# Last layer of a four-layer transformer kernel: memory order of knots and clusters, the place of the bias sums on GpSimd, and the engine that normalises batch 2

**Profiler page.** The page is one execution under the profiler, slowest core; times in us unless marked ns, Lnnn a source line. Parts: engine busy times, 40 slices in busy tenths (PEclk is TensorE's granted clock), DMA queues, the critical chain, the costliest instruction groups (busy, mean ns, idle before and its releaser), DMA issues.

```text
span 503.4 us, 10004 instructions
## 1 busy us (share of the span) xinstructions
PE 410.1 (81%) x2628; PEld 339.1 (67%) x2628; DVE 333.0 (66%) x1138; ACT 238.7 (47%) x635; POOL 231.1 (46%) x292
## 2 busy tenths in 40 slices
PE   5687787999799989979999985698999899944350
PEld 4576757998576768849999983466866677833240
DVE  5846544656667775634555676589766678678887
ACT  1432324666436443136767764367557466542231
POOL 3611762004731577774447776775113355351213
PEclk9986558999969995558999999899999999985555
DMA  7899853987257111133445642210000000000003
GB/s 209 245 391 408 283 124 107 321 300 247 56 180 259 31 48 43 43 98 87 128 121 155 163 117 63 54 28 1 0 2 1 0 1 1 1 1 1 0 1 83
DMA packets 60548, 55.42 MB, mean 110 GB/s; under 512 B 11922, under 2 KB 46446, under 8 KB 60366
## 3 DMA queue, kind: packets, MB, share of 16 engines
q1 hardware_dynamic: 53214, 43.64, 27.0%
q0 software_dynamic: 4736, 9.71, 6.7%
q10 hardware_dynamic: 2544, 1.44, 0.9%
HBM read 24.10 MB, written 30.67 MB: 109 GB/s over the span
## 4 chain that ended last, share of the span: by engine, by line
PE 45%; DVE 17%; SPq 15%; POOL 6%; issue 6%; ACT 5%; DVEq 4%; DMA 1%; ACTq 0%; POOLq 0%
SPq L439 14%; PE bank L2300 10%; PE bank L2313 9%; PE bank L2156 5%; PE bank L2172 4%; PE bank L2292 3%; PE bank L2161 3%; POOL wall L677 2%; PE bank L2187 2%; ACT xn L1683 2%; DVE stats L848 2%; POOL rstd L631 1%; PE bank L2443 1%; PE bank L2144 1%; DVE e_sb L1258 1%
## 5 line engine op out<-in xcount | busy, mean ns | idle before, releaser
L1777 ACT ACTIVATE r<-bank,b 128x128 f32<-128x128 f32 x218 | 66.0, 366 | 35.4 <-PE bank L2300 34.6
L631 POOL TENSOR_TENSOR rstd<-veps,mhalf 128x4 f32<-128x4 f32 x32 | 33.3, 1040 | 97.4 <-DVE veps L853 97.1
L2313 PE MATMUL bank<-wall,r 128*128 x436 | 65.9, 283 | 1.6 <-DVE h_sb L1338 1.5
L677 POOL DMA_INDIRECT vZ<-outbuf,slots x40 | 40.2, 1004 | 52.6 <-DMA outbuf<-h_sb 35.0
L2313 PEld LDWEIGHTS bank<-wall,r 128*128 128x128 f32 x436 | 55.8, 192 | 3.8 <-issue 2.5
L650 POOL DMA_INDIRECT outbuf<-h_sb,slots x48 | 46.6, 972 | 22.9 <-issue 14.1
L2300 PE MATMUL bank<-on,e_sb 128*128 128x128 f32 x348 | 57.0, 294 | 0.2 <-issue 0.2
L2172 PEld LDWEIGHTS bank<-vB,eT 128*128 128x128 f32 x384 | 50.6, 206 | 0.0
L2172 PE MATMUL bank<-vB,eT 128*128 128x36 f32 x384 | 50.5, 281 | 0.0
L2300 PEld LDWEIGHTS bank<-on,e_sb 128*128 128x128 f32 x348 | 47.1, 200 | 0.8 <-issue 0.8
L1707 ACT COPY eT<-bank 128x512 f32<-128x512 f32 x48 | 28.0, 584 | 39.2 <-PE bank L2161 39.1
(11 more groups left out here) (309 smaller groups left out, 864.4 us busy)
## 6 DMA issues: line engine op xcount, KB each, us to landing
outbuf<-zero SPq DMA_DIRECT2D x17, 1024.0 KB, 12.6
wall<-in_w SPq DMA_DIRECT2D x4, 2048.0 KB, 13.8
outbuf<-h_sb SPq DMA_DIRECT2D x66, 64.0 KB, 1.9
h_sb<-outbuf SPq DMA_DIRECT2D x63, 64.0 KB
h_sb<-rowbuf SPq DMA_DIRECT2D x23, 64.0 KB
outbuf<-h_sb POOLq DMA_DIRECT2D x20, 64.0 KB, 2.0
x<-in_x ACTq DMA_DIRECT2D x4, 256.0 KB, 5.8
b2all<-in_L_ffn_b SPq DMA_DIRECT2D x1, 1024.0 KB, 15.3
```

The source lines that it names most:

```text
L631: r = nc.gpsimd.tensor_tensor(rstd[:, at], veps[:, at], mhalf[:, 0:W], ALU.pow)
L677: nc.gpsimd.indirect_dma_start(tile_of(yg[l][b], w * K + k), None, outbuf[0:MOE[l][0] * REGION * P], bass.IndirectOffsetOnAxis(slots[:, c: ...
L1777: i = a.activation(hT[:, u * 512 + c * P:u * 512 + (c + 1) * P], bank[2 + u][:, c * P:(c + 1) * P], ACT.Relu, bias=b1[l][:, bass.ds(e * C ...
L2313: y = mm(bank[6 + s % 2][:, 0:P], hT[:, (s % 2) * 512 + c * P:(s % 2) * 512 + (c + 1) * P], wall[:, bass.ds(e * n + (WHALF + c * P), P)], ...
```

**Starting point.**

| what | value |
|---|---|
| time, median of 3 runs | 503.18 us (502.6 to 508.19) |
| profiled execution, its time and span | 505.1 us, 503.4 us |
| busy over the span | PE 410.1 (81%), DVE 333.0 (66%), ACT 238.7 (47%), POOL 231.1 (46%) |
| VectorE's veps, line 853, at 446.43, GpSimd's line 789 beside it | 0.60 us (0.17 at 440.74) |
| VectorE's seven clips, line 1489, at 447.83, line 789 beside them | 1.08 us (0.81 at 456.45) |
| VectorE's first knot, line 1495, at 450.68, line 789 beside it | 0.58 us (0.26 at 459.02) |
| VectorE's one-hot products, line 1530, at 477.69, GpSimd idle | 0.76 us for two |
| ScalarE's normalisation of batches 0 and 1, line 1963 | 488.94 to 492.13 |
| VectorE's last instruction ends | 500.66 |

**Reference program.**

```python
def calibrate(scores, knots, temperature):          # 8 knots
    f = sigmoid(scores / (temperature[0] + 1e-6)) * 7
    low = clip(int(f), 0, 6)
    return knots[low] + (f - low) * (knots[low + 1] - knots[low])

sigs = sign of signatures_raw at a threshold of 0.3          # 64 x 128
cluster_sigs = sign(sigs.reshape(8, 8, D).mean(axis=1))
cluster = argmax(calibrate(xf @ cluster_sigs.T))             # one of 8
gates = calibrate(xf @ sigs.T).reshape(-1, 8, 8)             # (cluster, tile in it)
tile = cluster * 8 + argmax(gates of that cluster)
comp = tanh(gelu(xf @ compress_w1 + compress_b1) @ compress_w2 + compress_b2)
hh = relu(einsum(comp, spline_w1[tile]) + spline_b1[tile])
mag = einsum(hh, spline_w2[tile]) + spline_b2[tile]
y = xf + mag * directions[tile] * output_scale
y = (y - mean(y)) / sqrt(var(y) + 1e-5) * norm_gamma + norm_beta    # then added to the residual
```

**Change tried.** Knots become the innermost axis of the calibration's scratch, and the sum over knots reads adjacent elements. An eighth column, constantly one, is multiplied with the first knot, and the separate addition goes. Signatures and table are laid out with clusters innermost, and the masks, the sum over clusters and the one-hot products with them. On GpSimd the bias sums of batches 0 to 2 move ahead of, or between, the powers of the norms, and that of batch 3 behind the lookup. Batch 2 is normalised by ScalarE, from reciprocal deviations that GpSimd prepares between the two passes of batch 0.

```diff
@@ -216,7 +216,7 @@
 
         sc7 = aB[4][:, 0:T * (NT + COMP)]
         c7 = sb("c7", 4 * T * 8)
-        part7 = wall[:, 3 * T * NT:3 * T * NT + (KNOTS - 1) * T * 4]
+        part7 = wall[:, 3 * T * NT:3 * T * NT + KNOTS * T * 4]
         st7, mv7, ve7, rs7, nm7 = sb("st7", T * 6), sb("mv7", T * 2), sb("ve7", T), sb("rs7", T), sb("nm7", T)
         sel7 = wall[:, 0:T * NT]
         one7 = wall[:, T * NT:2 * T * NT]
@@ -776,6 +776,7 @@
                     power(27)
                 if t in (9, 13):
                     power(28 + (t - 9) // W)
+            pool.wait_ge(s_c7, loads["s_c7"])
 
             def rows7(buf, b):
                 return tile_of(buf, b, S).rearrange("p (w f) -> p w f", w=W)
@@ -804,37 +805,32 @@
                                         hidden_of(hf).unsqueeze(2).to_broadcast(wide),
                                         cw2[:, :].rearrange("p (i g) -> p i g", i=2).unsqueeze(1).to_broadcast(wide), ALU.mult).then_inc(s_h7, 1)
 
-            def last_rows(b):
-
-                pool.wait_ge(s_n7, b + 1)
-                nc.gpsimd.tensor_tensor(rows7(y7, b), rows7(y7, b), all_rows(gamma), ALU.mult).then_inc(s_pw, 1)
-                pool.wait_ge(s_pw, 2 * (NORMS - 2 * B) + 2 + b)
-                nc.gpsimd.tensor_tensor(rows7(y7, b), rows7(y7, b), rows7(xb7, b), ALU.add).then_inc(s_op7, 1)
-
-            def last_power(b):
-
-                pool.wait_ge(s_var, NORMS + b)
-                nc.gpsimd.tensor_tensor(rs7[:, b * W:(b + 1) * W], ve7[:, b * W:(b + 1) * W], mhalf[:, 0:W], ALU.pow).then_inc(s_pw7, 1)
-
-            power(30)
-            pool.wait_ge(s_c7, loads["s_c7"])
-            hidden_bias(0)
+            def last_norm(first, last, n):
+
+                pool.wait_ge(s_var, NORMS + n)
+                nc.gpsimd.tensor_scalar(nm7[:, first:last], mv7[:, 2 * first:2 * last:2], -1.0, None, ALU.mult)
+                nc.gpsimd.tensor_tensor(rs7[:, first:last], ve7[:, first:last], mhalf[:, 0:last - first], ALU.pow).then_inc(s_pw, 1)
+                pool.wait_ge(s_pw, 2 * (NORMS - 2 * B) + 2 * n - 1)
+                nc.gpsimd.tensor_tensor(nm7[:, first:last], nm7[:, first:last], rs7[:, first:last], ALU.mult).then_inc(s_rstd, 1)
+
             add_beta(0)
             add_beta(1)
+            power(30)
+            add_beta(2)
+            hidden_bias(0)
             power(31)
-            add_beta(2)
             hidden_bias(1)
-            add_beta(3)
             weigh_hidden(0)
             weigh_hidden(1)
-            pool.wait_ge(s_var, NORMS + 1)
-            nc.gpsimd.tensor_scalar(nm7[:, 0:T // 2], mv7[:, 0:T:2], -1.0, None, ALU.mult)
-            nc.gpsimd.tensor_tensor(rs7[:, 0:T // 2], ve7[:, 0:T // 2], mhalf[:, :], ALU.pow).then_inc(s_pw, 1)
-            pool.wait_ge(s_pw, 2 * (NORMS - 2 * B) + 1)
-            nc.gpsimd.tensor_tensor(nm7[:, 0:T // 2], nm7[:, 0:T // 2], rs7[:, 0:T // 2], ALU.mult).then_inc(s_rstd, 1)
-            last_rows(0)
-            last_power(2)
-            last_power(3)
+            pool.wait_ge(s_par, 5)
+            add_beta(3)
+            last_norm(0, T // 2, 1)
+            pool.wait_ge(s_n7, 1)
+            nc.gpsimd.tensor_tensor(rows7(y7, 0), rows7(y7, 0), all_rows(gamma), ALU.mult).then_inc(s_pw, 1)
+            last_norm(2 * W, 3 * W, 2)
+            nc.gpsimd.tensor_tensor(rows7(y7, 0), rows7(y7, 0), rows7(xb7, 0), ALU.add).then_inc(s_op7, 1)
+            pool.wait_ge(s_var, NORMS + 3)
+            nc.gpsimd.tensor_tensor(rs7[:, 3 * W:4 * W], ve7[:, 3 * W:4 * W], mhalf[:, 0:W], ALU.pow).then_inc(s_pw7, 1)
 
 
         @block.vector
@@ -959,7 +955,7 @@
             def prepare7_clusters():
 
                 sigs = rhs7[:, CL:CL + NT]
-                sv = sigs.rearrange("p (c t) -> p t c", t=TPC)
+                sv = sigs.rearrange("p (t c) -> p t c", t=TPC)
                 v.tensor_tensor(csum[:, 0:CL], sv[:, 0], sv[:, 1], ALU.add)
                 for t in range(2, TPC):
                     dve.drain()
@@ -970,6 +966,7 @@
                 dve.drain()
                 v.tensor_tensor(rhs7[:, 0:CL], rhs7[:, 0:CL], csum[:, CL:2 * CL], ALU.subtract)
                 v.tensor_tensor(dknots[:, 0:KNOTS - 1], knots[:, 1:KNOTS], knots[:, 0:KNOTS - 1], ALU.subtract)
+                v.tensor_scalar(dknots[:, KNOTS - 1:KNOTS], knots[:, 0:1], 1.0, None, ALU.mult)
                 v.tensor_scalar(temp[:, 1:2], temp[:, 0:1], 1e-6, None, ALU.add)
                 dve.drain()
                 v.reciprocal(temp[:, 0:1], temp[:, 1:2])
@@ -1484,15 +1481,14 @@
             def calibrate(dst, fl):
 
                 n = half * 8
-                parts = part7[:, 0:(KNOTS - 1) * n].rearrange("p (k n) -> p k n", k=KNOTS - 1)
+                parts = part7[:, :].rearrange("p (n k) -> p n k", k=KNOTS)
+                risen = sel7[:, 0:KNOTS * n].rearrange("p (n k) -> p n k", k=KNOTS)
                 for k in range(KNOTS - 1):
-                    v.tensor_scalar(parts[:, k], fl, float(k), 0.0, ALU.subtract, ALU.max)
-                dve.drain()
-                v.scalar_tensor_tensor(parts, parts, 1.0, dknots[:, 0:KNOTS - 1].unsqueeze(2).to_broadcast([P, KNOTS - 1, n]), ALU.min, ALU.mult)
-                dve.drain()
-                v.tensor_reduce(dst, parts.rearrange("p k n -> p n k"), AX_X, ALU.add)
-                dve.drain()
-                v.tensor_scalar(dst, dst, knots[:, 0:1], None, ALU.add)
+                    v.tensor_scalar(parts[:, :, k], fl, float(k), 0.0, ALU.subtract, ALU.max)
+                dve.drain()
+                v.scalar_tensor_tensor(risen, parts, 1.0, dknots[:, :].unsqueeze(1).to_broadcast([P, n, KNOTS]), ALU.min, ALU.mult)
+                dve.drain()
+                v.tensor_reduce(dst, risen, AX_X, ALU.add)
                 dve.drain()
 
             def sigmoid(buf, count):
@@ -1514,11 +1510,11 @@
                 dve.wait_ge(s_ev, 2 * hf + 2)
                 of_tile = sc7[:, :].rearrange("p (w n) -> p w n", w=T)[:, tiles_of(hf), 0:NT]
                 chosen = sel7[:, hf * half * NT:(hf + 1) * half * NT]
-                v.tensor_tensor(chosen.rearrange("p (w c t) -> p w c t", w=half, t=TPC),
-                                of_tile.rearrange("p w (c t) -> p w c t", t=TPC),
-                                per_tile(2)[:, tiles_of(hf)].unsqueeze(3).to_broadcast([P, half, CL, TPC]), ALU.mult)
-                dve.drain()
-                v.tensor_reduce(per_tile(0)[:, tiles_of(hf)], chosen.rearrange("p (w c t) -> p w t c", w=half, t=TPC), AX_X, ALU.add)
+                v.tensor_tensor(chosen.rearrange("p (w t c) -> p w t c", w=half, t=TPC),
+                                of_tile.rearrange("p w (t c) -> p w t c", t=TPC),
+                                per_tile(2)[:, tiles_of(hf)].unsqueeze(2).to_broadcast([P, half, TPC, CL]), ALU.mult)
+                dve.drain()
+                v.tensor_reduce(per_tile(0)[:, tiles_of(hf)], chosen.rearrange("p (w t c) -> p w t c", w=half, t=TPC), AX_X, ALU.add)
                 dve.drain()
                 v.tensor_scalar(of_half(0, hf), of_half(0, hf), temp[:, 1:2], 88.0, ALU.mult, ALU.min).then_inc(s_sg, 1)
 
@@ -1527,9 +1523,9 @@
                 first_largest(per_tile(3)[:, tiles_of(hf)], per_tile(1)[:, tiles_of(hf)], TPC, half)
                 for b in range(2 * hf, 2 * hf + 2):
                     ws = slice(b * W, (b + 1) * W)
-                    v.tensor_tensor(one7[:, b * W * NT:(b + 1) * W * NT].rearrange("p (w c t) -> p w c t", w=W, t=TPC),
-                                    per_tile(2)[:, ws].unsqueeze(3).to_broadcast([P, W, CL, TPC]),
-                                    per_tile(3)[:, ws].unsqueeze(2).to_broadcast([P, W, CL, TPC]), ALU.mult).then_inc(s_oh, 1)
+                    v.tensor_tensor(one7[:, b * W * NT:(b + 1) * W * NT].rearrange("p (w t c) -> p w t c", w=W, t=TPC),
+                                    per_tile(2)[:, ws].unsqueeze(2).to_broadcast([P, W, TPC, CL]),
+                                    per_tile(3)[:, ws].unsqueeze(3).to_broadcast([P, W, TPC, CL]), ALU.mult).then_inc(s_oh, 1)
 
             def compressed(hf):
 
@@ -1590,7 +1586,7 @@
 
             def last_rows(b):
 
-                dve.wait_ge(s_pw7, b - 1)
+                dve.wait_ge(s_pw7, 1)
                 dve.wait_ge(s_xb, b + 1)
                 for w in range(b * W, (b + 1) * W):
                     i = v.scalar_tensor_tensor(tile_of(y7, w), tile_of(y7, w), rs7[:, w:w + 1], tile_of(xb7, w), ALU.mult, ALU.add)
@@ -1607,6 +1603,7 @@
                 dve.wait_ge(s_xb, b + 1)
                 v.tensor_tensor(rows7(y7), rows7(y7), rows7(xb7), ALU.add).then_inc(s_o7, 1)
 
+            v.memset(part7[:, :], 1.0)
             for t in range(-1, 19):
                 period(6, t)
             cluster_scores(0)
@@ -1632,11 +1629,8 @@
             last_stats(2 * W, 3 * W)
             last_stats(3 * W, 4 * W)
             scaled_rows(1)
-            centred(2)
-            dve.drain()
-            last_rows(2)
             centred(3)
-            dve.drain()
+            scaled_rows(2)
```

(9 more changed lines are left out.)

**Forecast.** The prediction took VectorE's chain from 446 us to the last store as the bound; -2.0 - 0.8 + 0.6 - 1.9 - 0.9 + 0.4 + 0.2 = -4.4 us gave 498.8 us, range 496.8 to 501.2.

**Outcome.** The edit saved 0.79% of the run time.

| | before | after |
|---|---|---|
| median of 20 runs | 504.1 us (500.87 to 508.19) | 500.44 us (496.74 to 504.33) |
| ratio, 95% interval | | 0.9921 [0.9899, 0.9942] |
| profiled execution, its span | 503.4 us | 500.3 us |
| last layer: start of VectorE's veps of batch 3 | 446.43 | 448.58 |
| end of VectorE's last instruction | 500.66 | 497.51 |

The kernel is faster by 0.79%, 504.1 x 0.0079 = 4.0 us (2.9 to 5.1 by the interval). The ratio leaves out one slow run of the kernel after (504.33 us); the medians in the table lie 3.66 us apart. Veps is the small VectorE operation that adds epsilon to the variances of a batch. In the pair of profiles the stretch that the change is about is 5.3 us shorter, while the work ahead of it took 2.15 us longer.

What follows compares the result with a forecast made beforehand.

Steps and rivals of the forecast that it cites:

- every microsecond of VectorE counts there: From 446 us to the last store VectorE works almost without pause; TensorE, ScalarE and GpSimd have slack.
- Shorter calibrations: Four calibrations in the last stretch lose the first knot's addition and sum adjacent elements: 4 x 0.49 = 2.0 us less.
- strided clips: In the calibrations 28 clips write a strided column: 0.5 to 1.2 us back if like strided reads, 0.6 taken.
- The two sums over clusters: Both sums on VectorE fall from 1.07 to about 0.68 us, 0.8 us less together.
- Waits under the bias sums: Moving the sums frees 0.93 us at the one-hot product and 0.43, 0.27, 0.32 at three other operations: 1.9 us.
- The end: Batch 2 takes two passes of about 0.68 us instead of two of 1.14: 0.9 us less, before give-backs.
- GpSimd's late addition: At the end, the addition for batch 0 falls onto VectorE's last statistics: about 0.4 us back.
- closer stores: At the end the last two stores stand closer together: 0.2 us more.
- The way to a slower time: Strided clips take twice as long (3.3 us more), bias sums hit other operations, VectorE waits about 2 us: near 505 us.

**Why the prediction was right, and which terms were off.**

**The main cause.** VectorE sets the pace from 446 us to the last store: there it waits for another engine only twice, 0.38 and 0.32 us for ScalarE, before and after alike. The change shortened VectorE's stretch, from the veps (the small operation that adds epsilon to the variances) of batch 3 to its last instruction, by 5.3 us, from 54.23 to 48.93. Two parts give most of it: the new order of knots and clusters took 2.66 us out of the calibrations and cluster sums, and the moved bias sums ended 1.96 us of waits. Alone, the moved bias sums made the stretch 2.02 us shorter, the new order 2.34, and batch 2 on ScalarE 0.65 (1.04 at its own place), 5.0 together. The timed gain is 4.0 us (2.9 to 5.1); the forecast was 4.4 less, 498.8 us with a range of 496.8 to 501.2, and 500.44 was measured.

**That the sum came so close is in part luck.** By the rows the forecast was 0.5 us short at the calibrations and 0.7 short at the end. A pause that it did not have took back 0.36, and some 1.2 us of what the rows add up to do not show in the timed gain.

**That every microsecond of VectorE counts there: right.** The end of the program followed the end of VectorE's last instruction by 2.74 us before and 2.79 after (spans are read to 0.1 us; the other kernels have 2.74 with batch 2 on VectorE and 2.80 or 2.81 with it on ScalarE).

**Shorter calibrations, forecast at 2.0 less 0.6 for strided clips, so 1.4 us: too small, because the 0.6 was mis-sized.** The four became 0.47, 0.45, 0.46 and 0.51 us shorter, 1.89 in all; without the strided clips it would be the forecast 2.0. The forecast expected 0.5 to 1.2 us back if strided writes cost like strided reads, and took 0.6. Seven strided clips of 64 elements take 0.84 against 0.81 us, so 0.12 us for all four calibrations. The price was not wrong for a long operation: when the product of 512 elements was made to write with the same step of 8, it took 1.08 against 0.69 us, 0.39 more, as much as the strided sum of 512 had over the adjacent one (1.07 against 0.69, 0.38). A clip of 64 elements at 0.12 us shows nearly none of it; whether its length or its kind of operation is the reason, no run separates.

The Trainium skill, "Vector Engine (DVE) Microarchitecture Reference", section 5.2, Measured stream behaviour on trn2, says that a stream which hops at every element runs slower, on reads and on writes alike. For a column it gives 1.05 ns with adjacent elements, 1.71 with a destination that hops 4 KiB at every element, and 2.50 with one that steps 24 words. By that an estimate for 512 elements is 0.34 or 0.74 us more; the 0.39 here, at a step of 8 words, lies near the first. For seven clips of 64 its estimate is 0.29 or 0.65 us; the 0.03 measured agrees with neither, and the measurement decides.

**The two sums over clusters, forecast at 0.8: right.** They fell from 1.07 and 1.08 to 0.69, 0.77 us together.

**Waits under the bias sums, forecast at 1.9: right.** Veps gave 0.43, the clips 0.27, the first knot 0.32, the one-hot products 0.94: 1.96. With the bias sums moved and nothing else, all four fell to their short durations (0.17, 0.81, 0.25 and 0.76). Which operation pays depends on what starts under the bias sum: with the layout alone the third bias sum, ending at 449.94, held a comparison to 450.03, and with batch 2 alone it held a product to 1.73 us instead of 0.63. Not every operation is held: with the layout alone, a maximum that began and ended inside the third bias sum took 0.22, as elsewhere, and the eight operations that read the lookup from PSUM took 2.16 us with batch 3's bias sum beside them and without it. That is why the new place of that sum costs nothing. Batches 0 to 2 were moved to where VectorE mostly waits for TensorE.

The Trainium skill, "SBUF — State Buffer", section Who interferes with whom, has this as a rule: VectorE and GpSimd share a pair of ports, a VectorE operation with two inputs in SBUF, or one in a two-port mode, waits for a whole GpSimd operation that reads SBUF and came first, and a reduction never does. The rows here agree, with the products, comparisons and clips held and the maximum at 0.22 us. They do not agree for every GpSimd operation: its powers of four columns, 1.0 to 1.4 us long, held none, and after the change a VectorE product of 512 that began at 493.35, inside the power of 492.76 to 494.15, took its 0.69. There the measurement decides.

**The end, forecast at 0.9 less, 0.4 back for GpSimd's late addition and 0.2 back for closer stores, so 0.3: too small.** From the last veps to the end VectorE took 5.17 instead of 6.20 us, 1.03 less, and 1.04 less with this part alone. Batch 2 itself gave 0.95, as forecast. GpSimd's addition held the last veps to 0.34 instead of 0.17, so 0.17 and not 0.4; the stores gave back some 0.05 (2.79 against 2.74); and the first pass over batch 3 is now followed by other work, so VectorE starts the next operation 1.04 us after that pass began and not 1.28, which the forecast left out.

**Not forecast: a pause of 0.36 us more.** Before the eight aggregates of the first half VectorE stands still for 0.43 us instead of 0.07, with no engine named as releaser. It is 0.42 or 0.43 in all three kernels with the new layout and 0.07 in all three without, so it comes to this place with the layout. Pauses of this size without a releaser stand at other places too: 0.44 us at 417.92 in the kernel before, ahead of the stretch, and at the same instruction in the other two without the layout, but not in those with it. So the edit may have moved a pause into the stretch instead of adding one; no run tests that, and what makes the pause is open.

The terms as measured, -1.89 - 0.77 - 1.96 - 1.03 + 0.05 + 0.36, give -5.2 us, against 5.3 for the stretch less 0.05 for the stores. The timed gain is smaller, 4.0, with an interval that ends at 5.1. The work ahead of the stretch differs from profile to profile: it took 446.43 us before, 448.58 after, 447.15 with the bias sums alone, 445.07 with the layout alone and 445.41 with batch 2 alone. The layout's own additions ahead of the stretch (a fill of the scratch, one small operation) do not show as a delay, since the kernel with the layout alone came there first. Whether the whole change costs something there, up to some 1 us, is not settled.

**The way to a slower time did not come.** The strided clips did not take twice as long (0.84 against 0.81 for seven), the moved sums held up no other operation (the one new wait, 0.17 at the last veps, is under GpSimd's late addition for batch 0), and batch 2 was ready at 493.12 for a VectorE that came at 495.00.

**What to carry to other kernels.**

Where one engine sets the pace, look first for operations of one shape with two durations in the same trace, and for what another engine runs beside the long ones: moving that to where the engine waits anyway, or under operations that are not held (here those with an input from PSUM), gained 2 us without touching the engine itself. If two operations must hand over a layout, try both sides for the stride: here seven clips of 64 elements paid 0.03 us for it, and one product of 512 paid 0.39. The same wait is still there under the two products of the compressed hidden rows on GpSimd, where a VectorE product takes 1.77 instead of 0.69 us after the change; moving those was not tried.

**What was not expected of the hardware.**

The price of a strided write is not the same for each element: 0.39 us on a product of 512, 0.004 on a clip of 64 (0.03 for seven, 448 elements in all). And a hold is not tied to an instruction: the same bias sum cost VectorE 0.32 us when the addition of the first knot came beside it, 0.31 with a comparison, and 1.10 with the product (1.73 against 0.63), because the place of the bias sum against VectorE (it began 3.5, 3.6 and 2.2 us after the veps) decided which operation started under it.
